# A DLRM tower in float32 precision on 8 cores: first layers by output column block with weights stationary

**Profile.** One profiled execution on the slowest core, in us unless ns is written; L12 is line 12 of the kernel. 1 busy time (PEld: TensorE's weight loads), 2 busy tenths in 40 slices (PEclk: granted clock), 3 DMA queues, 4 the chain that ended last, 5 costly groups with the idle time before them and its releaser, 6 DMA issues.

```text
span 187.0 us, 2122 instructions; the slowest of 8 cores (179.0 to 187.0 us)
## 1 busy us (share of the span) xinstructions
PE 160.8 (86%) x698; PEld 127.7 (68%) x698; DVE 132.0 (71%) x152; ACT 92.6 (49%) x113; POOL 36.2 (19%) x38
## 2 busy tenths in 40 slices
PE   6349983399999999999999999999999999499900
PEld 3048861278888887788888888888888887467600
DVE  5215962087993878999999999887759967794110
ACT  3225612126253259896485547264558647872200
POOL 2737877308784000000000000000000000000000
PEclk9958996579999999999999999999999999879995
DMA  4999999914878999999899998798895899900000
GB/s 43 291 295 310 262 273 303 329 53 149 326 207 210 301 291 341 300 214 387 317 281 293 309 295 293 218 315 236 282 259 176 248 299 306 370 14 0 0 0 0
DMA packets 13104, 43.93 MB, mean 235 GB/s; under 512 B 2179, under 2 KB 2453, under 8 KB 13094
## 3 DMA queue, kind: packets, MB, share of 16 engines
q1 hardware_dynamic: 11270, 38.56, 65.7%
q0 software_dynamic: 1824, 5.25, 11.0%
HBM read 43.80 MB, written 0.00 MB: 234 GB/s over the span
## 4 chain that ended last, share of the span: by engine, by line
PE 43%; DVE 6%; DMA 4%; issue 3%; ACT 2%; ACTq 0%; DVEq 0%
PE psum L447 39%; DMA w_raw<-in_weights 4%; DVE w_hl L653 3%; PE psum L423 2%; PE psum L516 1%; ACT x_hl L553 1%; DVE x_hl L670 1%; DVE row_buf L692 1%; ACT w_hl L539 1%; PE psum L501 1%; DVE row_buf L701 0%; DVE x_hl L664 0%; PE psum L507 0%; ACT row_buf L564 0%; DVE weighted L772 0%
## 5 line engine op out<-in xcount | busy, mean ns | idle before, releaser
L447 PE MATMUL psum<-w_hl,x_hl 128*128 128x512 f32 x600 | 145.5, 400 | 7.2 <-issue 7.1
L447 PEld LDWEIGHTS psum<-w_hl,x_hl 128*128 128x128 f32 x600 | 114.7, 193 | 33.3 <-issue 9.4
L653 DVE TENSOR_TENSOR w_hl<-w_raw,w_hl 128x1024 fp32r<-128x1024 f32 x69 | 83.1, 1221 | 22.3 <-ACT w_hl L539 18.7
L539 ACT ACTIVATE w_hl<-w_raw 128x1024 fp32r<-128x1024 f32 x69 | 72.1, 1058 | 52.7 <-DMA w_raw<-in_weights 28.1
L396 POOL DMA_INDIRECT gather_rows<-in_table,quarter_idx x32 | 34.0, 1062 | 18.8 <-DVE iv L709 7.8
L553 ACT ACTIVATE x_hl<-psum 128x512 fp32r<-128x512 f32 (+1 forms) x16 | 7.7, 517 | 19.0 <-PE psum L423 15.5
L692 DVE TENSOR_TENSOR row_buf<-psum,bias_row 128x512 f32<-128x512 f32 x12 | 7.9, 684 | 7.7 <-remote 6.7
L670 DVE TENSOR_TENSOR x_hl<-psum,x_hl 128x256 fp32r<-128x256 f32 (+1 forms) x10 | 5.0, 525 | 10.6 <-PE psum L423 5.4
L423 PE MATMUL psum<-ident,row_buf 128*128 128x128 f32 x60 | 8.7, 277 | 2.5 <-ACT row_buf L564 2.5
L709 DVE STREAM_TRANSPOSE iv<-gather_rows 128x1024 f32<-128x1024 f32 x8 | 9.9, 1237 | 1.1 <-DMA gather_rows<-in_table,quarter_idx 1.1
L423 PEld LDWEIGHTS psum<-ident,row_buf 128*128 128x128 f32 x60 | 6.9, 140 | 5.3 <-ACT row_buf L564 4.0
(11 more groups left out here) (36 smaller groups left out, 22.1 us busy)
## 6 DMA issues: line engine op xcount, KB each, us to landing
w_raw<-in_weights SPq DMA_DIRECT2D x69, 512.0 KB
bias_row<-in_bias_rows SPq DMA_DIRECT2D x4, 512.0 KB, 10.9
gather_rows<-in_table,quarter_idx POOLq DMA_INDIRECT x32
w_top_sb<-in_w_top SPq DMA_DIRECT2D x1, 128.0 KB
ident<-in_identity SPq DMA_DIRECT2D x1, 64.0 KB
small_i<-in_small SPq DMA_DIRECT2D x1, 36.0 KB, 1.9
w_dense_sb<-in_w_dense SPq DMA_DIRECT2D x1, 34.0 KB
gather_rows<-in_table,idx POOLq DMA_INDIRECT x2
```

What stands on the lines that cost most here:

```text
L447: mm = nc.tensor.matmul(acc(a), x_hl[:, X_OF[key], x, k * P:(k + 1) * P], w_hl[:, c % HL_RING, w, cols], start=start and x == 0 and t == 0 ...
L539: nc.scalar.activation(w_hl[:, c % HL_RING, 0, :], w_raw[:, c % RAW_RING, :], ACT.Copy).then_inc(w_hi, 1)
L653: V.tensor_tensor(w_hl[:, c % HL_RING, 1, :], w_raw[:, c % RAW_RING, :], w_hl[:, c % HL_RING, 0, :], ALU.subtract).then_inc(w_lo, 1)
```

**Old kernel.**

| | before |
|---|---|
| time, median of three runs | 185.57 us (185.13 to 188.53) |
| span of the profiled execution, slowest core (core 1) | 187.0 us; the eight cores 179.0 to 187.0 |
| PE busy | 160.8 us, 86% of the span, 698 matmuls |
| PE weight load busy | 127.7 us, 68% |
| DVE busy | 132.0 us, 71% |
| ACT busy | 92.6 us, 49% |
| GpSimd busy | 36.2 us, 19% |
| DMA | 43.93 MB, mean 235 GB/s |

**Reference program.**

```python
e = jnp.stack([tbl_0[ids[:, 0]], ..., tbl_7[ids[:, 7]]], axis=1)      # 1024 x 8 x 1024
x_not = jnp.take(e, not_idx, axis=1)                                  # fields 2, 3
t = jnp.tanh(relu(x_not @ Wn1 + bn1) @ Wn2 + bn2)
iv = e.at[:, not_idx, :].set(t)
def pair_fuse(pairs, W1, b1, W2, b2):
    v = jnp.concatenate([iv[:, pairs[:, 0]], iv[:, pairs[:, 1]]], axis=-1)
    return relu(v @ W1 + b1) @ W2 + b2
and_out = pair_fuse([[0, 1], [2, 3]], Wa1, ba1, Wa2, ba2)
or_out = pair_fuse([[4, 5]], Wo1, bo1, Wo2, bo2)
z = (and_out.sum(1) + or_out.sum(1) + einsum('bfh,f->bh', iv, remaining)) / count
h = relu(concatenate([z, dense_ctx], 1) @ W_top1 + b_top1)
y = relu(h @ W_top2 + b_top2) @ W_top3
```

**Modification.** The NOT layers and the first AND layer are computed with the weight block stationary. A chunk now holds all eight row blocks of one block of 128 output columns. For each row block the hi weight is loaded and 512 columns move past it (hi and lo of both row sets, 128 samples each), then the lo weight is loaded and 256 columns move (hi of both row sets). The result has output features on partitions. ScalarE copies the half that holds the lo products, VectorE adds it, the other half and the bias, which is now one number per partition. TensorE no longer turns the outputs of these layers. The OR layer, the second layers and the tower keep their form; OR's bias is added after its turn. Seven slots instead of eight fields are gathered by quarter rows (fields that are not NOT inputs, in order), the tanh results get slots of their own, and the NOT rows are gathered in half rows. The weight queue waits only for the four NOT gathers, before chunk 1. The small result is turned to one row by TensorE, copied by ScalarE, and stored as one row of 128 numbers. The core of the diff:

```diff
+W2 = 2 * ROWS
...
+AHEAD = 4
...
-    return min(CHUNKS, c + 1 + min(HL_RING - 2, SPLIT_AHEAD + max(0, c - C_PAIR + 4) // 2))
...
+    return min(CHUNKS, c + AHEAD)
...
+WIDES = 3 * KT
+WIDE_RING = 4
+def wide_last_chunk(a):
+    layer, j = divmod(a, KT)
+    return (C_N1 + j, C_N2 + j, C_PAIR + 4 * j + 1)[layer]
+WIDE_AT = {wide_last_chunk(a) + 1: a for a in range(WIDES)}
...
+NOT_PIECES = {0: [(0, 4), (4, 4)], 1: [(0, 2), (2, 2), (4, 4)]}
...
 TURNS_AT = {
-    0: [("not", 0, 2), ("not", 0, 3), ("not", 0, 1), ("not", 1, 2), ("not", 1, 3), ("not", 1, 1)],
-    6: [("hid", 0, 0), ("hid", 1, 0)],
-    9: [("hid", 0, 1), ("hid", 1, 1)],
-    14: [("tanh", 0, 0), ("tanh", 1, 0)],
-    18: [("tanh", 0, 1), ("tanh", 1, 1)],
-    33: [("and", 0, 0)],
-    34: [("or", 0, 0)],
-    52: [("and", 0, 1)],
-    53: [("or", 0, 1)],
-    61: [("z", 0, 0)],
-    64: [("z", 0, 1), ("z", 0, 2)],
-    68: [("top", 0, 0), ("top", 0, 1)],
+    0: [("not", 0, 0), ("not", 1, 0), ("not", 1, 1), ("not", 0, 1), ("not", 1, 2)],
+    34: [("or", 0)],
+    49: [("or", 1)],
+    61: [("z", 0)],
+    64: [("z", 1), ("z", 2)],
+    68: [("top", 0), ("top", 1)],
 }
...
+SIDES_AT = {
+    13: [(0, 0, 4), (2, 0, 4)],
+    14: [(1, 0, 4), (3, 0, 4)],
+    15: [(0, 4, 3), (2, 4, 3)],
+    16: [(0, 7, 1), (2, 7, 1), (1, 4, 3), (3, 4, 3), (1, 7, 1), (3, 7, 1)],
+    17: [(4, 0, 4), (5, 0, 4), (4, 4, 4), (5, 4, 4)],
+}
+START = [0, ("not", 0, 0), ("not", 1, 0), ("not", 1, 1), 1, ("not", 0, 1), ("not", 1, 2), 2, 3]
...
-FIELD_AT = {2: 0, 3: 1, 5: 2, 7: 3, 9: 4, 10: 5, 12: 6, 13: 7}
...
+SLOT_AT = {2: 0, 4: 1, 6: 2, 8: 3, 10: 4, 12: 5, 13: 6}
+REST_AT = {19 + 3 * s: s for s in range(ALL_SLOTS)}
...
-                if c == 2:
-                    sp.wait_ge(not_gathers, NOTS)
-                if gathers_before(c) > gathers_before(c - 1):
-                    sp.wait_ge(field_gathers, gathers_before(c))
+                if c == 1:
+                    sp.wait_ge(not_gathers, 2 * NOTS)
                 chunk(c)
-                name = LOADS_AT.get(c)
-                if name == "top":
...
-            sp.dma_start(out, y_sb[:]).then_inc(stored, 16)
+            sp.wait_ge(y_copied, 1)
+            sp.dma_start(out.rearrange("r o -> o r"), y_row[:]).then_inc(stored, 16)
...
+            halves = table.rearrange("r (q c) -> (r q) c", q=2)
+            pool.wait_ge(not_ready, 1)
+            for h in range(2):
+                for i in range(NOTS):
+                    nc.gpsimd.indirect_dma_start(gather_rows[:, i, h * HALF:(h + 1) * HALF], None, halves,
+                                                 bass.IndirectOffsetOnAxis(idx[:, h, i:i + 1], 0),
+                                                 engine_sem=not_gathers).then_inc(not_gathered[i][h], 16)
+            pool.wait_ge(slots_ready, 1)
             quarters = table.rearrange("r (q c) -> (r q) c", q=Q)
...
-            def products(c, key, kk, a, start, stop):
-                if start:
-                    open_acc(a)
-                for x, ready in enumerate((x_hi, x_lo)):
-                    pe.wait_ge(ready, split_with_tile(key, kk * TILES) + 1)
+            def wide(c, x, a, first, last, split_of):
+                bank = wide_bank(a)
+                if first:
+                    if a >= WIDE_RING:
+                        pe.wait_ge(summed, a - WIDE_RING + 1)
+                    elif a == 3:
+                        pe.wait_ge(x_lo, splits_for(("not", 1, 1)))
+                pe.wait_ge(w_lo, c + 1)
+                seen = 0
+                for k in range(KT):
+                    need = split_of(k)
+                    if need > seen:
+                        pe.wait_ge(x_lo, need)
+                        seen = need
+                    nc.tensor.matmul(bank, w_hl[:, c % HL_RING, 0, k * P:(k + 1) * P], x[:, k, :],
+                                     start=first and k == 0, stop=False)
+                    mm = nc.tensor.matmul(bank[:, 0:W2], w_hl[:, c % HL_RING, 1, k * P:(k + 1) * P], x[:, k, 0:W2],
+                                          start=False, stop=last and k == KT - 1)
+                mm.then_inc(chunk_done, 1)
...
+            for j in range(KT):
+                wide(C_N1 + j, x_not, j, True, True,
+                     lambda k: splits_for(*[("not", i, next(n for n, (f, b) in enumerate(NOT_PIECES[i]) if f <= k < f + b))
+                                            for i in range(NOTS)]))
+            for j in range(KT):
+                wide(C_N2 + j, x_hid, KT + j, True, True, lambda k: splits_for(("hid", k)))
+            for j in range(KT):
+                for side in range(2):
+                    wide(C_PAIR + 4 * j + side, x_side[side], 2 * KT + j, side == 0, side == 1,
+                         lambda k: splits_for(side_split(side, k), side_split(2 + side, k)))
+                half = j // 4
+                for i in range(2):
+                    c = C_PAIR + 4 * j + 2 + i
+                    if c in TURNS_AT:
+                        for t in TURNS_AT[c]:
+                            turn(t)
+                    kk = 2 * (j % 4) + i
...
+            pe.wait_ge(y_done, 1)
+            nc.tensor.matmul(psum[0:1, Y_BANK, 0:P], y_sb[:], ident[:], start=True, stop=True).then_inc(y_turned, 1)
...
+            def read_low(a):
+                act.wait_ge(chunk_done, wide_last_chunk(a) + 1)
+                if a >= 2:
+                    act.wait_ge(summed, a - 1)
+                nc.scalar.activation(low_sum[:, a % 2, :], wide_bank(a)[:, W2:2 * W2], ACT.Copy).then_inc(low_copied, 1)
+            def write_tanh(j):
+                a = KT + j
+                act.wait_ge(summed, a + 1)
+                nc.scalar.activation(iv[:, SLOTS:ALL_SLOTS, j * P:(j + 1) * P],
+                                     total[:, a % 2, :].rearrange("p (f n) -> p f n", f=NOTS),
+                                     ACT.Tanh).then_inc(tanh_written, 1)
+            def relu_pair(j):
+                a = 2 * KT + j
+                act.wait_ge(summed, a + 1)
+                if j >= 2:
+                    act.wait_ge(pair_summed, j - 1)
+                nc.scalar.activation(pair_row[:, j % 2, :], total[:, a % 2, ROWS:W2], ACT.Relu).then_inc(pair_relu, 1)
...
+            act.wait_ge(y_turned, 1)
+            nc.scalar.activation(y_row[:], psum[0:1, Y_BANK, 0:P], ACT.Copy).then_inc(y_copied, 1)
...
+            def add_low(a):
+                layer, j = divmod(a, KT)
+                if a == 0:
+                    dve.wait_ge(bias_in, 16)
+                dve.wait_ge(low_copied, a + 1)
+                if KT + 2 <= a < 2 * KT + 2:
+                    dve.wait_ge(tanh_written, a - KT - 1)
+                elif a >= 2 * KT + 2:
+                    dve.wait_ge(pair_relu, a - 2 * KT - 1)
+                V.scalar_tensor_tensor(out=total[:, a % 2, :], in0=wide_bank(a)[:, 0:W2],
+                                       scalar=bias_sb[:, layer, j:j + 1], in1=low_sum[:, a % 2, :], op0=ALU.add,
+                                       op1=ALU.add).then_inc(summed, 1)
+            def add_pair(j):
+                a = 2 * KT + j
+                dve.wait_ge(pair_relu, j + 1)
+                V.scalar_tensor_tensor(out=pair_sum[:, j % 2, :], in0=total[:, a % 2, 0:ROWS], scalar=0.0,
+                                       in1=pair_row[:, j % 2, :], op0=ALU.max, op1=ALU.add).then_inc(pair_summed, 1)
...
+            def add_or(half):
+                dve.wait_ge(turned, TURN_NO["or", half] + 1)
+                V.tensor_tensor(or_sum[:].rearrange("p (k n) -> p k n", n=P),
+                                psum[:, turn_bank(("or", half)), :].rearrange("p (k n) -> p k n", n=P),
+                                over(bias_sb[:, 3, half * HT:(half + 1) * HT], 2, [P, HT, P]),
+                                ALU.add).then_inc(or_summed, 1)
...
+def blocks(w):
+    return w.reshape(KT, P, KT, P).transpose(2, 1, 0, 3).reshape(KT, P, CHUNK)
...
-    n1 = halves(x["L0_rec_Wn1"])
-    n2, a2, o2 = (halves(field_columns(x["L0_rec_W" + n])) for n in ("n2", "a2", "o2"))
-    pair = np.stack([halves(field_rows(side)) for n in ("a1", "o1") for side in x["L0_rec_W" + n].reshape(2, H, H)],
-                    axis=2)
+    n1 = blocks(x["L0_rec_Wn1"])
+    n2 = blocks(field_columns(x["L0_rec_Wn2"]))
+    a1 = np.stack([blocks(field_rows(side)) for side in x["L0_rec_Wa1"].reshape(2, H, H)], axis=1)
+    o1 = np.stack([halves(field_rows(side)) for side in x["L0_rec_Wo1"].reshape(2, H, H)], axis=1)
+    pair = np.concatenate([a1, o1.reshape(KT, 2, P, CHUNK)], axis=1)
+    a2, o2 = (halves(field_columns(x["L0_rec_W" + n])) for n in ("a2", "o2"))
```

More of the change, by code:

```diff
@@ L56 @@
            for kk in range(KC // 2)]
-WARM = 3
+WARM = 5
 RAW_RING, HL_RING = 6, 6
+AHEAD = 4
 WEIGHT_PARTS = ((1, 0), (0,))
-SPLIT_AHEAD = 2
 def split_until(c):
-    return min(CHUNKS, c + 1 + min(HL_RING - 2, SPLIT_AHEAD + max(0, c - C_PAIR + 4) // 2))
[L73 to L87, removed]
+    return min(CHUNKS, c + AHEAD)
@@ L135, with splits_at @@
```

(161 more changed lines are left out.)

456 lines of the change are left out of this document (216 added, 240 removed).

**Outcome.** The edit cost 4.4% of the run time.

The kernel became slower: 195.93 us (median of four executions, 193.99 to 196.38) against 187.05 us (four, 185.13 to 188.85), a ratio of 1.044 with a 95% interval of 1.032 to 1.056. (The 185.57 us further up is the median of the first three of these four.) On the two chips of the experiments four or more cores of the kernel before had a granted clock of about 0.81 in every execution (195 to 203 us), so each variant is compared with the changed kernel instead (194.3 to 195.7 us when repeated there, 194.5 to 197.6 us with an edit that gained nothing), by those executions alone in which no core fell to that clock.

The account below looks back on a forecast made before the run. TensorE was taken to bound the kernel; 185.6 us plus 2.4 us of TensorE work, minus 4 us of idle time recovered and 1 us at layer borders, gave 183 us, range 177 to 190.5 us.

Parts of the forecast that it names:

- The step that failed: At the layer borders: a microsecond less, since seven of eight row blocks are ready when a layer ends.
- The premise behind it: Where the change acts: TensorE bounds the kernel, busy 44.91 of 45.00 us from 60 to 105 us.
- instead of 6.8 us: NOT and AND chunks: 2.94 us each instead of 2.72 us in the new matmul form, adding 6.8 us over 32 chunks.
- 4.4 us of transposes gone: On TensorE: 40 of 76 transposes go, at 0.110 us each, giving back 4.4 us.
- grow by 2.4 us: TensorE's own work: grows by 2.4 us, from 6.8 us of added matmul time and 4.4 us of transposes saved.
- 4 us from dropping the holds: Slowest core, 28 to 37.5 us: 4 us of TensorE's 6.1 us idle recovered without holds, with fewer gathered and bias bytes.
- The feared opposite: Stall at 28 to 37.5 us: full DMA queues, unheld weights crowd them, 190 us; chance of over 2% slower 0.22.
- the sum: Whole kernel: 185.6 + 2.4 - 4 - 1 = 183 us.
- taken as neutral: Store at the end, 7.9 us behind its issue: turn and copy add about 0.5 us, a single row may save as much.

**Why the prediction was wrong.**

The forecast was 183 us, a small gain; the kernel took 195.9 us against 187.1 us, a ratio of 1.044.

**The main cause.** The order of work on ScalarE and VectorE made the layer borders expensive. For each block of 128 output columns the two engines hand over to each other four times, and each step waits for the one before: add 0.48, split 0.42, round weights 1.05, remainder of the weights 1.24, with small overlaps 3.08 us per chunk where TensorE needs 2.83 us. The two were 4.3 us late at the first block, because the weights that ScalarE had to round ahead of it came late, they never caught up, and at the end of NOT layer 2, with the splits of the AND inputs in the same order, a block took 4.1 us. A chunk now holds all eight row blocks, so it cannot be finished without the last block of the layer before. TensorE waited 10.9 us from chunk 8 to chunk 18 (median core; 3.4 us before the change) and ran the matmuls after the long waits at 0.63 us instead of 0.40 us. With the same instructions in another order, weights before activations in the first 17 iterations, and nothing else changed, the last product ended at 180.1 us instead of 189.0 us and the kernel took 190.4 us; with that order up to iteration 48 the second layers too fell from 31.2 to 27.9 us, and it took 187.1 to 189.2 us. Before the change the last product ended at 172.3 us, so the order is worth about half of the 16.7 us.

**The step that failed** was "Layer borders should also cost a microsecond less, since seven of eight row blocks are ready when a layer ends". It took the blocks as ready when TensorE had finished them. They are ready when two other engines, in their own order, have read, added and split them. NOT layer 2 and the first two AND chunks, which hold the two borders, took 2.4 + 6.6 us more instead of 1 us less, and the short lead in weights that the same order leaves goes with 3.6 us more in the second layers. The premise behind it, that TensorE bounds the kernel, holds only while the other two keep up. Their busy shares before the change, 49% for ScalarE and 71% for VectorE, hid the ring: it is a latency, and both engines idle in it (5.09 and 7.48 us busy of 9.5 us in the NOT layer).

**The matmul form.** A pair of 512 and 256 columns was to cost 0.367 us; it costs 0.354 us, so 32 chunks add 32 x (2.83 - 2.72) = 3.5 us instead of 6.8 us, and with 4.4 us of transposes gone TensorE's own work did not grow by 2.4 us but shrank by about 1 us. From chunk 18 to 48, where nothing else waits, the stage grew by 0.5 us in 61.5 us. The form itself costs TensorE almost nothing; what it costs is the wait for the last block. (TensorE's busy time still grew, by 5.4 us, since it counts matmuls at the lower clock for longer.)

**The holds.** The forecast counted on 4 us from dropping the holds that keep weight loads behind gathers, because core 1's TensorE idled for 6.1 us between 28 and 37.5 us before the change. This term was wrong in two ways. No other core had that hole, and the next slowest took 185.2 us against core 1's 187.0 us, so filling it on core 1 could lower the time of the slowest core by 1.8 us at most. And the holds are not shown to be its cause: with them put back alone in the changed kernel the hole did not return (9.50 us busy on seven cores, 8.56 us on one). What they do in the changed kernel is worse, in NOT layer 2 and the first AND chunks: with them it took 205.8 to 207.9 us instead of 195.9 us, so dropping most of them was right, for a reason that was not forecast. The feared opposite, weights that crowd the gathers until the kernel takes 190 us, named the right sign for another reason: gathers came late on some cores, but with the weights held back they came later still.

**The start.** It was not in the sum. The first product starts at 15.2 us instead of 13.0 us: all turns of both NOT fields now stand ahead of it, and the last of their four half-row gathers landed at 13.6 to 15.4 us on the four cores whose trace tells it, where the first field alone, landed at 10.5 to 11.3 us, was enough before. The weights of chunk 1 also wait for these gathers now, to 8.8 to 9.3 us instead of 2.1 us, and from there the 4.3 us lag of the first block comes. This was read from the traces and not tried by itself; with the wait moved back behind chunk 1, together with the other holds, ScalarE reached the first block 3.7 us earlier.

**The store.** Storing the result as one row was taken as neutral: what the row would save, the turn and the copy ahead of it would cost. It gave back 6.1 us: 1.5 us behind the issue instead of 8. With the old store put back alone the changed kernel took 199.7 to 206.0 us. Had the rest been forecast rightly, this term alone would have missed the time by 6 us; as it was, it hid part of the loss.

**What stays open.** Even with the better order in the first 17 iterations the last product ends 8 us later than before: 2.2 us at the start, 0.7 us in NOT layer 1, 2.3 us at the first two AND chunks, where gathers that land late take part (a wait of 5.0 us on one core), 2.2 us in the second layers, which the order up to iteration 48 removes, and 0.4 us elsewhere. How much of it the late first weights cause, and how much the need for all eight row blocks would cost with no lag at all, was not isolated.

**What to carry to other kernels.**

When a layer is turned so that its first piece needs the whole of the layer before, its cost at the border is the latency of everything between the last product and the ready operand, on every engine, in queue order. Write down for ScalarE and VectorE the ring of waits per block and compare its sum, not their busy share, with TensorE's time per block. Put work that needs nothing of the block, here the next weights, where one engine would wait for the other. When one core has a stall that the others lack, ask how far the next slowest core is behind it. And price the last store: here it was worth as much as a layer border.

**What the runs showed of the hardware.**

- A store of 128 numbers of 4 bytes, one per partition, issued by SyncE, keeps the kernel from ending for 6.7 to 8.8 us on 14 of the 16 cores profiled with it, and for 13.7 and 14.1 us on the other two; the same 512 bytes as one row take 1.5 us on all eight cores of every profile with it. The Trainium skill (DMA: Bandwidth & Descriptors, Anatomy of one DMA) gives about 2.0 us fixed per transfer plus its bytes, for the path of GpSimd; the row from SyncE is below that, and the column far above it.
- Matmuls of 512 and 256 columns in turn, each with its own load of 128 x 128 weights, start 0.354 us apart per pair, less than 0.227 + 0.140 us from runs of one kind.
